# Copying the down weights of all 32 steps to bf16 in DRAM during the gate/up stage

**Profile.** One profiled execution on the slowest core, in us unless ns is written; L12 is line 12 of the kernel. 1 busy time (PEld: TensorE's weight loads), 2 busy tenths in 40 slices (PEclk: granted clock), 3 DMA queues, 4 the chain that ended last, 5 costly groups with the idle time before them and its releaser, 6 DMA issues.

```text
span 2315.0 us, 34820 instructions; the slowest of 8 cores (2292.7 to 2315.0 us)
## 1 busy us (share of the span) xinstructions
PE 2198.2 (95%) x11809; PEld 1075.9 (46%) x11809; DVE 1367.5 (59%) x1990; ACT 639.9 (28%) x1091; POOL 459.3 (20%) x435
## 2 busy tenths in 40 slices
PE   3998988899979999999999999999999999989999
PEld 2545656565634444444444444444443444434444
DVE  4754544434577768586775848767554644476444
ACT  4635666623322222222222222222221000000000
POOL 0000000000013333344333334434431000000000
PEclk9999999999989999999999999999999999999999
DMA  9602354433488798979988898875856775876675
GB/s 230 184 13 45 54 84 64 73 68 92 131 193 156 139 188 132 206 130 164 172 146 187 138 182 154 161 166 108 202 109 219 168 159 145 270 264 160 149 152 119
DMA packets 109485, 340.20 MB, mean 147 GB/s; under 512 B 9282, under 2 KB 55682, under 8 KB 87170
## 3 DMA queue, kind: packets, MB, share of 16 engines
q0 software_dynamic: 28160, 177.74, 44.9%
q1 hardware_dynamic: 69058, 128.77, 18.8%
q10 hardware_dynamic: 12096, 31.46, 4.8%
HBM read 442.77 MB, written 72.91 MB: 223 GB/s over the span
## 4 chain that ended last, share of the span: by engine, by line
PE 85%; DMA 6%; DVE 4%; issue 3%; ACT 1%; DVEq 0%; ACTq 0%; POOL 0%; SPq 0%; POOLq 0%
PE PS L978 64%; PE PS L840 4%; PE PS L716 4%; PE PS L703 2%; PE PS L691 2%; DMA AR<-wgu 2%; PE PS L762 2%; PE PS L742 2%; DMA AR<-y_d 1%; DMA AR<-wdnb_d 1%; DMA AR<-Wv 1%; PE PS L875 1%; PE PS L972 1%; DVE AR L1169 1%; ACT AR L1632 1%
## 5 line engine op out<-in xcount | busy, mean ns | idle before, releaser
L978 PE MATMUL PS<-AR 128*128 128x512 bf16 x7392 | 1618.8, 381 | 20.8 <-ACT AR L1744 6.4
L978 PEld LDWEIGHTS PS<-AR 128*128 128x128 bf16 x7392 | 720.1, 98 | 904.4 <-issue 55.3
L1744 ACT COPY AR<-PS 128x512 f32<-128x512 f32 x352 | 206.2, 586 | 716.1 <-PE PS L978 689.3
L634 POOL TENSOR_TENSOR AR<-AR 128x512 f32<-128x512 f32 x88 | 118.0, 1341 | 479.7 <-ACT AR L1744 479.7
L1437 DVE TENSOR_TENSOR AR<-AR 128x1024 bf16<-128x1024 bf16 x88 | 68.4, 778 | 221.4 <-DMA AR<-wgu 176.8
L1647 ACT ACTIVATE AR<-PS,AR 128x512 bf16<-128x512 f32 (+5 forms) x306 | 163.5, 596 | 101.1 <-PE PS L742 100.6
L1795 ACT COPY AR<-PS 128x512 f32<-128x512 f32 x19 | 11.1, 586 | 528.5 <-PE PS L978 426.3
L621 POOL TENSOR_TENSOR AR<-AR 128x512 f32<-128x512 f32 x88 | 124.3, 1413 | 141.8 <-ACT AR L1748 141.5
L716 PE MATMUL PS<-AR 128*128 128x512 bf16 x512 | 132.4, 383 | 10.9 <-ACT AR L1632 8.8
L628 POOL TENSOR_TENSOR AR<-AR 128x512 f32<-128x512 f32 x88 | 125.0, 1420 | 48.4 <-ACT AR L1768 41.8
L1411 DVE TENSOR_TENSOR AR<-PS,AR 128x1024 bf16<-128x1024 f32 x112 | 131.1, 1210 | 0.0
(11 more groups left out here) (124 smaller groups left out, 1804.7 us busy)
## 6 DMA issues: line engine op xcount, KB each, us to landing
AR<-wgu POOLq DMA_DIRECT2D x88, 1024.0 KB, 11.6
AR<-xln_d SPq DMA_DIRECT2D x56, 512.0 KB, 17.9
AR<-wdn POOLq DMA_DIRECT2D x20, 1408.0 KB, 11.6
AR<-x_perm SPq DMA_DIRECT2D x24, 1024.0 KB, 10.6
act_d<-AR SPq DMA_DIRECT2D x88, 256.0 KB, 10.3
wdnb_d<-wdn POOLq DMA_DIRECT2D x12, 1408.0 KB, 23.2
AR<-wdnb_d POOLq DMA_DIRECT2D x12, 1408.0 KB, 8.6
AR<-act_d SPq DMA_DIRECT2D x8, 1408.0 KB, 22.4
```

The source lines that it names most:

```text
L634: gp.tensor_tensor(out=TD, in0=TD, in1=TC, op=ALU.add).then_inc(u1_done, 1)
L978: ins = nc.tensor.matmul(bank, left(k), right(k), start=(first and k == 0), stop=(k == steps - 1), skip_group_check=True)
L1744: se.copy(out=out, in_=bank).then_inc(done, 1)
```

**Old kernel.**

| | before |
|---|---|
| median of 3 runs | 2317.03 us (2313.4 to 2433.22) |
| the profiled execution's own time, span | 2316.73 us, 2315.0 us |
| PE, DVE, ACT, POOL busy | 95%, 59%, 28%, 20% |
| DMA queue q0 (GpSimd's issues) | 177.74 MB, 44.9% of 16 engines |
| HBM read, written | 442.77 MB, 72.91 MB |
| copy to DRAM, issue to landing | x12, 1408 KB each, 23.2 us |
| gate/up load, issue to landing | x88, 1024 KB each, 11.6 us |
| gate/up stage, down stage | about 650 to 1780 us, from there to the end |

**Task.**

```python
x = x + attn(layernorm(x), Wq, Wk, Wv, Wo)
h = layernorm(x)                                        # per core 1024 tokens x 2048
scores = softmax(h @ gate_w.T)                          # 64 experts, top 8
scalar, soft = ...                                      # per group: weight sum, softmax in the group
xg = h[:, None, :] + einsum('ngi,ghi->ngh', soft, mask_up_w)
g = einsum('ngh,gih->ngi', xg, gate_proj_w)             # 8 groups, 1408 x 2048, f32 weights
u = einsum('ngh,gih->ngi', xg, up_proj_w)
a = silu(g) * u
d = einsum('ngi,ghi->ngh', a, down_proj_w)              # 8 groups, 2048 x 1408, f32 weights
x = x + einsum('ng,ngh->nh', scalar, d)
```

**Patch.** All 32 steps are in the list of steps that are copied, in place of 12. Five copies are issued per group, behind the loads of tiles 1, 3, 5, 7 and 9, in place of two behind tiles 4 and 8; the 32nd is issued in the seventh group. In the down stage every step then loads the bf16 copy. The wait for all copies, now 32, stands before the first load of a step; before, the first step's load waited for 12.

```diff
-    wdnb_d = nc.dram_tensor("wdnb_d", [12, 128, 5632], BF16, kind="Internal").ap()
+    wdnb_d = nc.dram_tensor("wdnb_d", [32, 128, 5632], BF16, kind="Internal").ap()
...
-    TURNED = (0, 1, 2) + tuple(range(12, 21))
+    TURNED = tuple(range(32))
...
             if n >= 1 and n + 2 < G * NI:
                 gp.wait_ge(gu_mm, gu_end(n - 1))
                 fetch_gate_up(n + 2)
-                if n % NI in (4, 8) and 2 * (n // NI) + n % NI // 8 < len(TURNED):
-                    cast_down(2 * (n // NI) + n % NI // 8)
+                if n % NI in (1, 3, 5, 7, 9) and 5 * (n // NI) + n % NI // 2 < len(TURNED):
+                    cast_down(5 * (n // NI) + n % NI // 2)
```

**Estimate beforehand.** TensorE bounds the gate/up stage, DMA engines close behind; added copies overfill them. 2317 us plus 115 for what does not fit, minus 7 from the down stage, about 2425, pulled to 2415 us by packet overlap; range 2335 to 2500 us.

**Outcome.** New time over old: 1.0822, so slower.

The changed kernel takes 2504.99 us (median of 4, 2497.58 to 2511.39), beside 2315.49 us for the kernel before (2313.4 to 2317.03): a ratio of 1.0822, 95% interval 1.0806 to 1.0839.

What follows compares the result with a forecast made beforehand.

Steps and rivals of the forecast that it cites:

- The room: Gate/up stage: 12 to 15% of a 133 us group is idle DMA time, 16 to 20 us, for three more copies.
- The rival: Gate/up: copies only fill idle DMA time, gate/up keeps pace, down-stage waits go; 2307 us; chance of within 2%: 0.13.
- the 115 us for what does not fit: Gate/up stage: DMA time beyond idle time, 12 to 27 us in each of 6.4 groups, 75 to 170 us.
- The size of a copy: Gate/up stage: DMA engine time of one copy, about 14 us from two windows, allowed 10 to 15 us.
- The 10 us taken off for overlap of packets: On the whole sum: some packet overlap that the shares don't show pulls about 2425 us to 2415 us.
- the 7 us from the down stage: Down stage: gain subtracted in the sum, counted as 5 to 10 us, as remaining steps load half the bytes.
- The slack "spent once": Gate/up stage: slack of about a tile is used up once, then late weights hold up TensorE tile by tile.
- The return: Down stage: half the bytes in remaining steps give back 5 to 10 us; TensorE's waits there total 13.4 us.

**Why the prediction missed: right in direction and in the limit, short by 90 us.**

The prediction was 2415 us in a range of 2335 to 2500 us; measured were 2505 us.

**What came true.** The DMA engines become the limit of the gate/up stage, and TensorE, which had waited for next to nothing there, is held up by late weights: gate/up loads hold 15% of the chain of work that ended last, 2% before. The room was sized rightly: 16 to 20 us of idle DMA time per group, room for about one copy more. With three copies per group in place of two, in tiles 5, 7 and 9, the kernel took 2342.4 and 2364.4 us, a ratio of 1.0129 to the kernel before (1.0012 to 1.0247), with tiles 5 to 10 of the third group at their old pace and the engines at 0.95. The rival, that copies would merely fill idle time, fell: with all five in tiles 4 to 8, away from the rows, the kernel still took 2484.5 us.

**The main cause.** Five copies and a group's loads need more DMA time than the group has. A copy takes 13 to 14 us of all 16 DMA engines: with the five copies in tiles 4 to 8, a tile with a load and a copy lasted 20.2 us in place of 12.4, at a DMA share of 1.01, and the load's share of that is 5.7 us. In a group without copies the first three tiles, in which the rows come back, keep the engines busy for 0.95 of their time, and the other eight for 0.56, some 44 us idle: room for three copies. With five copies the six groups together took 157 us more than before as a mean over the cores, 26 us each, and moving the copies away from the rows did not shorten these groups (165 us).

**The second cause, the place.** The seventh group has only two copies, in its tiles 1 and 3, and the engines are busy for three quarters of it; it still took 27 us more than before. With these two copies in tiles 4 and 5 it took 2 us more. Amount and place come to 184 us as means over the cores; the kernel took 190 us longer.

**The step that failed: the 115 us for what does not fit.** The prediction set three more copies against 18 us of idle time per group and put the rest into its sum at 18 us for each of 6.4 groups. Measured were 26 us, as a mean, in each of the six groups with five copies, and 27 us in the seventh, which the sum had counted as 0.4 of a group, 7 us.
- The size of a copy, 10 to 15 us, held the measured 13 to 14 us, but 115 us goes with 12 us a copy, below the middle of that range. With 13.8 us, three copies less 18 us of room are 23 us per group.
- The sum also supposed that the engines, once they are the limit, are busy all the time. In the changed kernel's second to sixth groups they stood at 0.92 to 0.95 on the slowest core, 8 to 12 us idle per group as means over the cores. With the copies in tiles 4 to 8 they stood at 0.97 to 0.99, a copy took more of their time, and the groups were as long. So the missing 8 us per group are measured, but not split between the size of a copy and idle time.
- Idle time was counted over the whole group, as if a copy could use it wherever it lay. By that sum the seventh group's two copies fit. The same twelve copies as before, two per group, only moved from tiles 4 and 8 to tiles 1 and 3, took the kernel from 2317 to at least 2431 us, some 18 us a group: tiles 2 to 4 of the third group took 61.0 us in place of some 37, and in the tiles behind them the DMA share fell to 0.57.
- The 10 us taken off for overlap of packets had nothing behind them, and no run shows them; the 7 us from the down stage did not come either.

VectorE's waits for late stores and rows (101.5 and 53.7 us on the slowest core) are not shown to cost anything in the groups with five copies: with the copies in tiles 4 to 8 VectorE waited for neither, but 420.8 us for gate/up loads, and those groups took as long.

**The slack "spent once".** The prediction let a slack of about a tile be spent once, before late weights hold up TensorE. With two copies in tiles 1 and 3, tiles 5 to 10 of the third group ran at their old pace, and yet each of the next three groups lost 18 to 20 us again. That the slack came back in those tiles fits these numbers, but no run shows it by itself.

**The return.** The down stage was to give back 5 to 10 us; from the last gate/up load to the end it took 591 us, before 592 us, so it gave back nothing. Half the bytes per load shortened VectorE's waits for down weights (97.5 us on f32 and 41.7 us on bf16 weights before, 109.6 us on bf16 after), which TensorE hardly felt: its waits there were 13.4 us before and 16.2 us after.

**Two pages beside it.** The Trainium skill, page "HBM Reference", section "Specifications (TRN2)", gives a core about 358 GB/s of HBM when both cores of a pair stream. The gate/up load comes near that in the trace: 2.10 MB of f32 in 5.7 us of engine time are 368 GB/s. A copy reads 2.88 MB and writes 1.44 MB in HBM, so an estimate by that figure is 12.1 us; 13 to 14 us were measured. Whether the DMA engines or the HBM behind them set the time of a copy, no run here tells apart.

**What to carry to other kernels.**

Work for the DMA engines that is moved off one stage has to be priced in engine time, from a window that holds it and one that does not. It has to fit twice: its sum into the idle time of a loop's whole period, which five copies did not, wherever they stood; and each piece into the idle share of the very tiles that it will run beside, which two copies in the first tiles did not, though the period had room. If loads are issued a fixed number of tiles ahead, idle DMA time behind a jam is lost. And before bytes are saved in a stage, look whether its critical engine waits for them: VectorE's waits for weights in the down stage were long, and TensorE's were not.

**What was not expected.**

- Cutting the copies into 512 rows brought stores and rows in earlier by a third or more and made the kernel only about 1% faster, if at all: with the engines full, a wait that is removed at one buffer turns up at another.
- Where TensorE was held up, its granted clock fell: 0.84 as a mean over the 61 us jam with two copies in tiles 1 and 3, so that the lower of its two levels (1.2 GHz beside 2.4) was granted for part of it, and 1.00 or 0.99 ahead of it and behind it. In the changed kernel TensorE's busy time per group rose from about 136.5 to 141 us. How much of that was on the path, and so in the 26 us a group, was not separated.
